# Expert gate-times-up products moved from VectorE to GpSimd, the floor of the denominators folded into the pair product, and a new order of the work

### What does this kernel compute?

```python
# conditioning: _bi_wkv(r=x, k=side, v=side, ...)
a_t = a_{t-1} * decay + ek * v        # forward and reverse, the same for b_t with ek
num = nf + nb - ekv + euk * vf
den = df + db - ek + euk
base = sigmoid(r) * (num / maximum(den, 1e-08))
out = base * (0.8 + 0.2 * tf)
# layer 0
h = silu(gate) * up                   # for each expert: (320, 256) x (256, 2*176)
out_buf = einsum('eci,eid->ecd', h, w_down)
y = y.at[tok].add(w[:, None] * gathered)
shared = (silu(x @ g) * (x @ u)) @ shared_w_down      # inner width 704
x = x + y + shared
# layer 1
x = x + relu(c @ W_up.T) @ W_down.T + sum(softmax(top2)) * (c @ W_expert)
```

### What does the change do?

The product of an expert's gate and up half leaves VectorE. ScalarE copies the up half out of PSUM behind the silu, and GpSimd multiplies the two from SBUF; PSUM banks of expert chunks are freed by the copy. The floor of 1e-8 on the denominators covers one of the two halves only; the other half's floor is the first operation of the fused pair product and of the quotient, and the pair lies in PSUM. Two chunks of sample 3, not one, run ahead of the experts. The tables of steps, fills, routing and scatters are set anew, and five of the last sample's recurrence steps stand behind the experts. The gathers of samples 2 and 3 land in another buffer, and recurrence steps may stand between the gathers.

```diff
-SPLIT = 1
-EARLY_AT = 4
-EARLY = 5
-FILL = {3: 19, 8: 1, 9: 2}
+SPLIT = 2
+EARLY_AT = 1
+EARLY = 8
+FILL = {2: 3, 3: 17}
...
-STEPS0 = (5, 0, 4, 0, 0, 0, 0, 1, 0, 2, 1, 2, 1, 2, 0, 0, 0, 0, 0)
-STEPS1 = (0, 0, 0, 0, 0, 0, 0, 0, 0, 0, 0, 0, 0, 1, 1, 0, 2, 0, 0, 1, 0, 0, 4, 1, 0, 0, 2, 1, 2, 1, 1, 0, 3, 0, 0)
+STEPS0 = (6, 0, 1, 2, 1, 0, 0, 0, 1, 2, 0, 1, 2, 1, 1, 0, 0, 0, 0)
+STEPS1 = (0, 0, 0, 0, 0, 0, 0, 0, 0, 0, 0, 0, 0, 0, 1, 0, 0, 1, 2, 0, 0, 1, 0, 0, 4, 1, 0, 1, 3, 1, 1, 0, 2, 0, 1, 0, 5, 0, 0, 0, 0, 0, 0, 0)
...
-SPREAD = {2: 0, 10: 3, 11: 3, 15: 8}
+SPREAD = {6: 0, 10: 3, 11: 3, 13: 4, 15: 8}
...
-MAX_ON_VECTOR = (1, 3, 4, 6, 7)
+MAX_ON_VECTOR = (1, 2, 3, 5)
...
-                    nc.gpsimd.tensor_scalar(euk[:, l, b], euk[:, l, b], 1e-8, None, ALU.max).then_inc(den_floored, 1)
+                    nc.gpsimd.tensor_scalar(euk[:, l, b, 1], euk[:, l, b, 1], 1e-8, None, ALU.max).then_inc(den_floored, 1)
...
+            def hidden_expert(c):
+                _, e, j = chunks[c]
+                if c == nearly:
+                    pool.wait_ge(hid_ready, nearly)
+                pool.wait_ge(silu_ready, c + 1)
+                pool.wait_ge(ups_ready, c - nearly + 1)
+                if e >= 2:
+                    pool.wait_ge(mo_ready, 2 * (e - 1))
+                if j == 0:
+                    up, g, dst = ups[0:IA, c % 4], gate_a[0:IA, c % 2], hidm[:, e % 2, 0, 0:CAP]
+                else:
+                    up, g, dst = ups[0:IB, c % 4], gate_a[0:IB, c % 2], hidm[0:IB, e % 2, 1, 0:CAP]
+                nc.gpsimd.tensor_tensor(dst, up, g, ALU.mult).then_inc(hid_ready, 1)
...
             for c in range(nlate + 1):
                 behind_steps(c)
+                if nearly <= c < nlate:
+                    hidden_expert(c)
...
+            gather(0)
+            for c in range(nlate + 1, nchunks):
+                behind_steps(c)
+            gather(1)
+            behind_steps(nchunks)
+            gather(2)
+            behind_steps(nchunks + 1)
+            gather(3)
...
                 nc.scalar.activation(dst, src, ACT.Silu).then_inc(silu_ready, 1)
+                if kind == "expert":
...
+                    if c >= nearly + 4:
+                        act.wait_ge(hid_ready, c - 3)
+                    if j == 0:
+                        src, dst = ub[chunk_banks[c][1]][0:IA, 0:CAP], ups[0:IA, c % 4]
+                    else:
+                        src, dst = bank0[0:IB, 0:CAP], ups[0:IB, c % 4]
+                    nc.scalar.copy(dst, src).then_inc(ups_ready, 1)
...
-                        after(tick(nc.vector.tensor_scalar(eu, eu, 1e-8, None, ALU.max)))
+                        after(tick(nc.vector.tensor_scalar(eu[:, 1], eu[:, 1], 1e-8, None, ALU.max)))
...
-                    nc.vector.tensor_tensor(pair[:], eu[:, 0], eu[:, 1], ALU.mult).then_inc(paired, 1)
+                    nc.vector.scalar_tensor_tensor(out=pair, in0=eu[:, 0], scalar=1e-8, in1=eu[:, 1], op0=ALU.max, op1=ALU.mult).then_inc(paired, 1)
...
-                    nc.vector.tensor_tensor(rden[:], pair[:].unsqueeze(1).to_broadcast([P, CH, T]), eu[:, ::-1], ALU.mult).then_inc(rden_ready, 1)
+                    nc.vector.scalar_tensor_tensor(out=rden[:], in0=eu[:, ::-1], scalar=1e-8, in1=pair.unsqueeze(1).to_broadcast([P, CH, T]),
+                                                   op0=ALU.max, op1=ALU.mult).then_inc(rden_ready, 1)
...
             for c in range(nearly, nlate):
                 for l, b, step in plan[c]:
                     wkv(l, b, step)
-                hidden(c)
...
-            for l, b, step in plan[nlate]:
-                wkv(l, b, step)
             for c in range(nlate, nchunks):
+                for l, b, step in plan[c]:
+                    wkv(l, b, step)
                 hidden(c)
```

More of the change, by code:

```diff
@@ L30 @@
 L1W = CH * (3 * C + E)
-SPLIT = 1
-EARLY_AT = 4
-EARLY = 5
-FILL = {3: 19, 8: 1, 9: 2}
+SPLIT = 2
+EARLY_AT = 1
+EARLY = 8
+FILL = {2: 3, 3: 17}
 AHEAD = 5
[L36 to L43, removed]
+HIGH_AT = (5, 17)
+HOLD = (1, 2, 3)
+SILU_FIRST = (5, 7, 8, 10, 12, 17)
+TURN_AT = (5, 11, 15)
+ROUTE_AT = (7, 11, 15)
+RANK_AT = (10, 12, 16)
+PLACE_AT = (8, 12, 15)
 FETCH_AT = 32
 STEPS = 6
-STEPS0 = (5, 0, 4, 0, 0, 0, 0, 1, 0, 2, 1, 2, 1, 2, 0, 0, 0, 0, 0)
-STEPS1 = (0, 0, 0, 0, 0, 0, 0, 0, 0, 0, 0, 0, 0, 1, 1, 0, 2, 0, 0, 1, 0, 0, 4, 1, 0, 0, 2, 1, 2, 1, 1, 0, 3, 0, 0)
-DOWN_BEHIND = (11, 12, 18)
-TAKE_BEHIND = (14, 17, 18)
-GATE_AT = (1, 8)
-SPREAD = {2: 0, 10: 3, 11: 3, 15: 8}
+STEPS0 = (6, 0, 1, 2, 1, 0, 0, 0, 1, 2, 0, 1, 2, 1, 1, 0, 0, 0, 0)
+STEPS1 = (0, 0, 0, 0, 0, 0, 0, 0, 0, 0, 0, 0, 0, 0, 1, 0, 0, 1, 2, 0, 0, 1, 0, 0, 4, 1, 0, 1, 3, 1, 1, 0, 2, 0, 1, 0, 5, 0, 0, 0, 0, 0, 0, 0)
+DOWN_BEHIND = (10, 13, 19)
+TAKE_BEHIND = (10, 17, 19)
+GATE_AT = (7, 12)
+SPREAD = {6: 0, 10: 3, 11: 3, 13: 4, 15: 8}
 H0_ON_VECTOR = (0, 3)
-Q1_ON_VECTOR = (0, 3)
-PADS_AT = (1, 1, 1, 5, 5, 5)
-MAX_ON_VECTOR = (1, 3, 4, 6, 7)
+Q1_ON_VECTOR = (3,)
+PADS_AT = (5, 5, 5, 5, 5, 5)
+MAX_ON_VECTOR = (1, 2, 3, 5)
 def adaln_ffn(nc, x_cm, x_tm, k_cm, cond, wu, router, sup, sdn, mup, mdn, l1w, out):
@@ L88, in adaln_ffn @@
         cond_s = sb("cond_s", [P, B, 64])
-        pair = cond_s[:].rearrange("p b s -> p (b s)")
         zsum = sb("zsum", [P, B])
@@ L119, in adaln_ffn @@
         got = buf[:].rearrange("p q r d -> p (q r) d")[:, 0:8].rearrange("p (k n) d -> p k n d", k=2)
-        got2 = ekv[:].rearrange("p b c t -> p (b c t)").rearrange("p (k n d) -> p k n d", k=2, n=TB * 2)
+        got2 = mup_s[:].rearrange("p e c m -> p (e c m)")[:, 0:2 * TB * 2 * C].rearrange("p (k n d) -> p k n d", k=2, n=TB * 2)
         h1, hid1 = (hid[:, i, 0:2 * CH].rearrange("p (k c) t -> p k c t", k=2) for i in range(2))
+        ups = hid[:, 0].rearrange("p j t -> p (j t)")[:, 0:4 * CAP].rearrange("p (k t) -> p k t", k=4)
         l1_s = htok[:].rearrange("p n d -> p (n d)")[:, 0:L1W]
@@ L152, in adaln_ffn @@
         ub = hb[0:3] + dn
+        pair = hb[3][:, T:2 * T]
         decay = hb[3][:, 0:2 * B * CH].rearrange("p (l b c) -> p l b c", l=2, b=B)
@@ L176, in adaln_ffn @@
         plan = []
-        for c in range(nlate + 1):
+        for c in range(nchunks + B):
             n0 = STEPS0[c] if c < len(STEPS0) else 0
             n1 = STEPS1[c] if c < len(STEPS1) else 0
-            if c == nlate:
+            if c == nchunks + B - 1:
                 n0, n1 = len(steps0), len(steps1)
@@ L185, in tiles_done, with wait_banks @@
             return CH + n
-        def chunk_before(c):
-            need = 0
+        def wait_banks(eng, c):
+            late = early = 0
             for b_ in chunk_banks[c]:
                 last = max((i for i in range(c) if b_ in chunk_banks[i]), default=-1)
-                need = max(need, last + 1)
-            return need
+                if nearly <= last < nlate:
+                    late = max(late, last - nearly + 1)
+                else:
+                    early = max(early, last + 1)
+            if early:
+                eng.wait_ge(hid_ready, early)
+            if late:
+                eng.wait_ge(ups_ready, late)
         ld_k, ld_x = sems("ld_k", B), sems("ld_x", B)
@@ L241, in adaln_ffn @@
         hid_ready = sem("hid_ready")
+        ups_ready = sem("ups_ready")
         sh_ready = sem("sh_ready")
@@ L491, in _, with gather @@
             pool.wait_ge(routed, 1)
-            for b in range(B):
+            def gather(b):
                 if b == 2:
-                    pool.wait_ge(q1_ready, B)
+                    pool.wait_ge(up_ready, nlate)
                 for i in range(TB):
@@ L499, in _, with add_expert @@
                             in_offset=bass.IndirectOffsetOnAxis(ap=get_at[:, j, b * TB + i:b * TB + i + 1], axis=0)).then_inc(gathered[b], 16)
-            for b in range(1, B - 1):
+            def add_expert(b):
                 for i in range(TB):
@@ L503, in _ @@
                     pool.wait_ge(ex_taken, n + 1)
-                    nc.gpsimd.tensor_tensor(xt[:, n], nf[:, i], xt[:, n], ALU.add).then_inc(ex_added, 1)
+                    nc.gpsimd.tensor_tensor(xt[:, n], gate_a[:, i, 0:C], xt[:, n], ALU.add).then_inc(ex_added, 1)
+            gather(0)
[6 more added lines that the diff above has]
+            gather(3)
+            add_expert(1)
+            behind_steps(nchunks + 2)
+            add_expert(2)
+            behind_steps(nchunks + 3)
         @block.scalar
@@ L579, in silu @@
                 bank0 = ub[chunk_banks[c][0]]
-                kind, _, j = chunks[c]
+                kind, b, j = chunks[c]
                 if kind == "shared":
@@ L590, in silu @@
                 nc.scalar.activation(dst, src, ACT.Silu).then_inc(silu_ready, 1)
+                if kind == "expert":
+                    if c == nearly:
+                        act.wait_ge(sh_ready, B - 1)
+                    if c >= nearly + 4:
+                        act.wait_ge(hid_ready, c - 3)
+                    if j == 0:
```

(31 more changed lines are left out.)

### Where does the old version spend its time?

The page is one execution under the profiler, slowest core; times in us unless marked ns, Lnnn a source line. Parts: engine busy times, 40 slices in busy tenths (PEclk is TensorE's granted clock), DMA queues, the critical chain, the costliest instruction groups (busy, mean ns, idle before and its releaser), DMA issues.

```text
span 188.5 us, 2457 instructions
## 1 busy us (share of the span) xinstructions
PE 153.7 (82%) x768; PEld 131.9 (70%) x768; DVE 134.2 (71%) x283; ACT 79.6 (42%) x185; POOL 103.7 (55%) x110
## 2 busy tenths in 40 slices
PE   0189999999959686297997999999999791299992
PEld 0168888888848574286996999989888580188881
DVE  1999979999999755905889597996983531196424
ACT  4899924461620510203539557827322100205550
POOL 4549577976687878910325936583527777000330
PEclk9999999999999999969999999999999998569999
DMA  5999999980120221850401361221223333101111
GB/s 136 214 377 368 400 392 211 207 312 23 56 102 13 83 94 57 254 193 2 138 5 41 100 180 32 70 70 49 77 86 96 99 111 97 43 0 61 56 56 56
DMA packets 14844, 23.63 MB, mean 125 GB/s; under 512 B 1974, under 2 KB 10375, under 8 KB 14704
## 3 DMA queue, kind: packets, MB, share of 16 engines
q1 hardware_dynamic: 13152, 19.48, 33.4%
q0 software_dynamic: 1536, 3.99, 6.7%
q10 hardware_dynamic: 144, 0.00, 0.0%
HBM read 15.29 MB, written 8.39 MB: 126 GB/s over the span
## 4 chain that ended last, share of the span: by engine, by line
DVE 40%; PE 31%; issue 12%; another core or an unknown queue 7%; ACT 3%; POOL 3%; DMA 2%; DVEq 0%; POOLq 0%; ACTq 0%
PE dn L1007 15%; PE hb L1007 13%; DVE cond_s L778 5%; DVE nf L726 4%; DVE df L726 4%; DVE df L733 3%; DVE nf L733 3%; DVE hid L843 2%; DVE rden L784 2%; DMA wu_s<-wu 2%; DVE hidm L843 1%; PE dk L1007 1%; DVE bufT L851 1%; DVE cond_s L776 1%
## 5 line engine op out<-in xcount | busy, mean ns | idle before, releaser
L1007 PE MATMUL hb<-xc,sup_s 128*128 128x256 f32 x136 | 31.0, 380 | 1.8 <-issue 1.8
L1007 PEld LDWEIGHTS hb<-xc,sup_s 128*128 128x128 f32 x136 | 25.5, 190 | 5.4 <-issue 2.2
L590 ACT ACTIVATE gate_a<-hb 128x256 f32<-128x256 f32 (+3 forms) x38 | 15.2, 403 | 27.3 <-PE hb L1007 22.4
L1007 PE MATMUL dn<-sdn_s,hid 128*128 128x256 f32 x96 | 23.6, 404 | 3.7 <-DVE hid L843 3.6
L1007 PE MATMUL hb<-bufT,mup_w 128*112 128x320 f32 (+1 forms) x144 | 24.2, 318 | 1.6 <-DVE hidm L843 1.3
L1007 PEld LDWEIGHTS dn<-sdn_s,hid 128*128 128x128 f32 x96 | 19.0, 202 | 7.2 <-DVE hid L843 4.0
L1007 PEld LDWEIGHTS hb<-bufT,mup_w 128*112 128x112 f32 (+1 forms) x144 | 21.4, 179 | 3.4 <-DVE hidm L843 2.0
L1007 PE MATMUL dn<-mdn_s,hidm 112*128 112x256 f32 x96 | 22.1, 380 | 0.0
L468 POOL TENSOR_TENSOR mup_w<-mup_s,mup_w 128x704 fp32r<-128x704 f32 x8 | 13.7, 1719 | 11.7 <-ACT mup_w L605 11.7
L1007 PEld LDWEIGHTS dn<-mdn_s,hidm 112*128 112x128 f32 x96 | 17.6, 190 | 2.4 <-issue 0.3
L417 POOL DMA_INDIRECT slots_in<-htok,put_at x16 | 16.2, 1013 | 5.4 <-issue 5.4
(11 more groups left out here) (137 smaller groups left out, 315.8 us busy)
## 6 DMA issues: line engine op xcount, KB each, us to landing
mup_s<-mup SPq DMA_DIRECT2D x4, 704.0 KB, 15.7
slots_in<-outb SPq DMA_DIRECT2D x10, 256.0 KB, 9.4
slots_out<-outb SPq DMA_DIRECT2D x8, 256.0 KB, 2.2
buf<-slots_in SPq DMA_DIRECT2D x4, 384.0 KB, 3.7
k<-k_cm SPq DMA_DIRECT2D x4, 256.0 KB, 4.2
xc<-x_cm SPq DMA_DIRECT2D x4, 256.0 KB, 8.0
sup_s<-sup SPq DMA_DIRECT2D x2, 512.0 KB, 8.5
xt<-x_tm SPq DMA_DIRECT2D x1, 1024.0 KB, 10.6
```

The source lines that it names most:

```text
L590: nc.scalar.activation(dst, src, ACT.Silu).then_inc(silu_ready, 1)
L1007: return nc.tensor.matmul(dst, w, m, start=first, stop=last)
```

### How long did it take before?

| what | value |
|---|---|
| time, median of 3 runs | 188.06 us (188.02 to 190.22) |
| profiled execution, its own time | 190.22 us |
| its span | 188.5 us |
| busy TensorE / VectorE / ScalarE / GpSimd | 153.7 / 134.2 / 79.6 / 103.7 us |
| chain that ended last, by engine | VectorE 40%, TensorE 31%, issue 12%, an unknown queue 7%, ScalarE 3%, GpSimd 3% |

### What happened to the run time?

New time over old: 1.0124, so slower.

The kernel after takes 191.83 us (median of 12 runs, 190.36 to 194.86), the kernel before beside it 189.94 us (12 runs, 187.89 to 191.29). The ratio of the times is 1.0124, with a 95% interval of 1.0076 to 1.0173: slower by 1.2%, where 184.8 us was forecast. Executions of one kernel differ by some per cent: the ratios leave out those that are over 1.5% above the fastest of their kernel, so they are not exactly the ratios of the medians, and the profiled execution of after is such a one (194.86 us, 3.0 us above its median), so its stages are read for where the time sits and not for the exact sum.

A forecast was written before the change was run, and what follows sets the result against it. The prediction took TensorE as the limit among the experts. From 188.06 us it took 1.0 for the experts, 0.3 for smaller floors and earlier scatter, and 2.0 for the late stall: about 184.8 us, range 178.5 to 191.5 us.

The forecast's parts named there:

- the longer chain of copy and GpSimd product: Among the experts: ScalarE copy plus GpSimd product, 0.76 us longer than VectorE's product, mostly hidden; experts end about 1 us sooner.
- The rival named in the prediction: Among the experts: GpSimd's in-order work puts half the products' 0.76 us on TensorE's path, about 194 us; slower had chance 0.17.
- The front: Smaller floors and the earlier scatter were to bring some 0.3 us.
- The late stall of layer 1: Behind the experts: ScalarE's relu starts 9.6 us after its products; likeliest about 2 us of that goes.
- The forecast's own reading: Behind the experts: the 9.6 us is a delay in the engines' instruction supply while gathers run; can shrink, stay or move.

### Why was the prediction wrong?

**The main cause.** The kernel became 1.2% slower because VectorE's operations that read two operands from SBUF, or one in the tensor-by-scalar form, had to wait while GpSimd worked, at worst until it paused, and the sixteen products kept GpSimd at work for 39.9 us of the experts, where it had been 25.6 us. Among the experts five groups of such operations were stretched by about 15.8 us in sum, the cap of a table (the smaller of it and a constant, over 128x512) from 0.39 to 5.90 us at worst, and the experts took 59.8 us instead of 48.0. With the products left on GpSimd and these operations rewritten so that at most one operand comes from SBUF, the experts took 47.9 us and the kernel 182.7 us (0.964 of before), while GpSimd was as busy as in the changed kernel (39.5 and 39.9 us). With the products back on VectorE and all else as changed, it took 181.71 us (0.9545 of before). GpSimd's busy time alone is not enough: with the products on VectorE and idle ones of the same shape on GpSimd, each followed by a pause of 0.08 us or more, GpSimd was busy for 39.55 us, and no such operation took over 1.6 us.

**How the waits reached TensorE.** VectorE works in order, so the cap held from 119.22 to 125.12 us made the quotient behind it late; GpSimd, which works in order, waited 3.62 us for it before the next products, and TensorE then waited 2.04 us for a product and went on at a lower clock. The lines of the changed kernel's timeline:

```profile
127.62 0.69 DVE L834 SCALAR_TENSOR_TENSOR rden<-euk,dk 128x512 f32<-128x512 f32 x1
...
128.46 1.28 POOL L421 TENSOR_TENSOR euk<-euv,rden 128x512 f32<-128x512 f32 x1 [3.62 <-DVE rden L834]
...
129.69 1.69 POOL L501 TENSOR_TENSOR hidm<-hid,gate_a 112x320 f32<-112x320 f32 x2
...
131.43 3.98 PE L1053 MATMUL dn<-mdn_s,hidm 112*128 112x256 f32 x12 [2.04 <-POOL hidm L501]
```

There is a shorter way too. VectorE also splits the experts' tokens, and it came to one split only at 110.08 us, behind a floor of 3.17 us and a pair product of 3.47 us; TensorE waited 1.41 us for it, until 110.65 us.

**The step that failed.** The prediction said that the longer chain of copy and GpSimd product would be hidden and that the experts would end their work about 1 us sooner. They took 11.9 us longer. The duration of the product was nearly right (0.88 us against an estimate of 0.8), and by itself the chain is hidden: with the stretching removed TensorE was busy for all of the experts' 47.9 us. What was wrong is that VectorE's other operations were taken at their old lengths although GpSimd was about to be busy for 39.9 us of the stage instead of 25.6. The trace of before had the sign: its cap took 0.39 us at one place and 2.77 us at another, from 75.83 us on, while GpSimd ran from 73.78 to 78.31 us:

```profile
73.78 3.31 POOL L468 TENSOR_TENSOR mup_w<-mup_s,mup_w 128x704 fp32r<-128x704 f32 x2
...
75.83 2.77 DVE L738 TENSOR_SCALAR euk<-euk 128x512 f32<-128x512 f32 x1
77.04 1.27 POOL L372 TENSOR_TENSOR euv<-euk,k 128x512 f32<-128x512 f32 x1
```

**The rival named in the prediction** (GpSimd's order puts products on TensorE's path, 194 us) came near the time, and a wait of its kind is there (the 2.04 us), but the stretched operations made it, not the order. With the products moved ahead of the recurrence parts in GpSimd's queue the kernel took 195.49 us, longer than the 191.83 us of the change, and VectorE's floor was stretched to 7.14 us.

**The front**, the work ahead of the experts, was put at 0.3 us and measured 5.8 us, a second term that was mis-sized: the experts start at 82.8 us instead of 88.6. Before, the last shared product of VectorE came behind the cap stretched to 2.77 us, TensorE began the second shared products at 78.99 us, and the tokens of the experts waited until 85.96 us to be turned. In the changed kernel TensorE has done that work by 76.88 us and turns the tokens as soon as they land, at 79.52 us. That is read from the two traces; no run took this piece alone. Some of the gain goes again at once: at a granted clock of 0.66 in the stretch from 80 to 90 us the first 18 expert products take 5.11 us, where the first 18 before took 2.85 us.

**The late stall of layer 1**, a wait of ScalarE's relu behind no work of the kernel that the trace shows, was expected to lose 2.0 us. The relu starts 9.6 us after its products in the kernel before and 5.7 us after them in the changed one, and the stage from the experts to the end became 1.5 us shorter.

```profile
158.36 1.89 PE L1053 MATMUL hb<-hid,htok 128*128 128x256 f32 x8
...
160.30 0.68 DVE L903 TENSOR_TENSOR xt<-dn,xt 128x512 f32<-128x512 f32 x1
...
165.99 0.69 ACT L722 ACTIVATE hid<-hb,oscale 128x512 f32<-128x512 f32 x1 [9.43 <-remote]
```

The relu's wait shrank by 3.9 us, but from the relu to the end the changed kernel takes 27.1 us where 25.4 us were needed before, so that 1.5 us came near the forecast is luck. What holds the relu was not tested: in the run with the products back on VectorE the gap is 2.6 us and in the one with at most one operand from SBUF 9.1 us, and nothing in these traces names the cause. The forecast's own reading, a delay in the engines' supply of instructions, remains a guess.

**The Trainium skill beside the trace.** The Trainium skill, page "SBUF — State Buffer", section "Who interferes with whom", says that a "DVE instruction with two SBUF inputs contends with a GpSimd instruction that reads SBUF" (DVE is VectorE), that tensor-by-scalar operations can contend too, in modes that use two ports, and that an instruction of VectorE with at most one SBUF input outside those modes does not. The traces agree on all three: 6.16 us for a two-tensor cap, 5.90 us for a tensor-by-scalar one, 0.67 us with the constant in PSUM. The Trainium skill's page "SBUF — State Buffer", section "Summary: rules for kernel authors", has the second instruction to issue blocked until the first finishes. Here the measurement decides: the cap that stood at 119.22 us outlasted not only the instruction that was running but four more of GpSimd, to 124.83 us.

### What carries over to other kernels?

Before work moves to GpSimd, list the operations of VectorE in that stage that read two operands from SBUF or use the tensor-by-scalar form, and look in the trace for one whose length varies: 0.39 and 2.77 us for the same cap was the sign here. If GpSimd is to be busy for most of a stage, put one operand of those operations in PSUM (a constant will do): that took this kernel from 191.83 to 182.7 us with the products still on GpSimd. When a stretched operation sits on an engine with idle time, follow it to the next engine that works in order; its busy share does not show that it is late.

### What did the hardware show that was not expected?

- A waiting operation of VectorE can lose to several GpSimd instructions in a row (5.90 us over one that was running and four that started later, and 7.14 us with the products ahead of the recurrence parts). It need not get the next turn, though it sometimes does: a wait of 3.17 us ended between two GpSimd instructions without a pause.
- A short operation is not spared: one on 8 columns took 2.87 us, where another of the same shape just before it took 0.16 us.
- Two-tensor operations wait as tensor-by-scalar ones do (3.57 and 6.16 us with the constant in SBUF), while one operand from PSUM is enough to be free of it (0.42 to 0.67 us at the same place).
